# Scaling the probabilities on GpSimd before the product, in the first attention of a two-layer transformer kernel

## What was changed

The row sums are inverted one unit ahead. GpSimd multiplies the probabilities of unit i+1 by the inverse sums, in place, during unit i: first the second copy of the 64 context columns, then all 320 columns. The transposes wait for that. Since the rows are then scaled, the products of both heads with Wo add up in one accumulation per row block, and x gets two additions a unit, scaled by the gate alone.

```diff
-        def pe_wo(pe, g, i, hh):
+        def pe_wo(pe, g, i, c):
...
-            for c in range(TB):
-                pe.wait_ge(a_acc, per_g(4 * UNITS0, g) + 4 * i + 2 * hh + c + 1)
+            pe.wait_ge(a_acc, per_g(2 * UNITS0, g) + 2 * i + c + 1)
+            for hh in range(2):
                 q0 = hh * SEQ + c * P
                 for n, (o, w) in enumerate(((oT_hi, wo_hi), (oT_hi, wo_lo), (oT_lo, wo_hi))):
-                    mm = pe.matmul(wo_bank[c][:, :], o[:, q0:q0 + P], w[:, par, hh, :], start=n == 0, stop=n == 2)
-                mm.then_inc(a_wo, 1)
+                    mm = pe.matmul(wo_bank[c][:, :], o[:, q0:q0 + P], w[:, par, hh, :], start=hh == 0 and n == 0,
+                                   stop=hh == 1 and n == 2)
+            mm.then_inc(a_wo, 1)
...
-        def ve_gain(ve, g, i):
+        def ve_rec(ve, g, i):
             ve.wait_ge(a_exp, per_g(4 * UNITS0, g) + 4 * i + 4 + 2)
-            ve.reciprocal(rinv[:, :], rsum[:, i % 2, :]).then_inc(a_rec, 1)
-            ve.wait_ge(a_rec, per_g(UNITS0, g) + i + 1)
-            ve.tensor_scalar(gain[:, :], rinv[:, :], tg[:, 0:1], None, ALU.mult).then_inc(a_gain, 1)
+            ve.reciprocal(rinv[:, i % 2, :], rsum[:, i % 2, :]).then_inc(a_rec, 1)
...
-        def ve_add0(ve, g, i, hh, c):
...
-            ve.scalar_tensor_tensor(out=x_sb[:, t, :], in0=wo_bank[c][:, :], scalar=gain[:, j:j + 1],
+        def ve_add0(ve, g, i, c):
+            t = TB * (i % 4) + c
+            ve.wait_ge(a_wo, per_g(2 * UNITS0, g) + 2 * i + c + 1)
+            ve.scalar_tensor_tensor(out=x_sb[:, t, :], in0=wo_bank[c][:, :], scalar=tg[:, 0:1],
                                     in1=x_sb[:, t, :], op0=ALU.mult, op1=ALU.add).then_inc(a_acc, 1)
...
@@ ve_unit0
             ve_pT(ve, g, i, 1)
-            ve_gain(ve, g, i)
+            if not (last and i + 1 >= UNITS0):
+                ve_rec(ve, g, i + 1)
             ve_pT(ve, g, i, 2)
...
-            ve_add0(ve, g, i, 0, 0)
-            ve_add0(ve, g, i, 0, 1)
+            ve_add0(ve, g, i, 0)
...
-            ve_add0(ve, g, i, 1, 0)
-            ve_add0(ve, g, i, 1, 1)
+            ve_add0(ve, g, i, 1)
...
@@ ve_attn0
             ve_max(ve, 0, 1, 3)
+            ve_rec(ve, 0, 0)
...
-        def po_dup(po, g, i):
-
-            po.wait_ge(a_exp, per_g(4 * UNITS0, g) + 4 * i + 4 + 2)
-            po.tensor_tensor(prob[:, i % 2, :, KVL0:NCH0 * P], prob[:, i % 2, :, SEQ:KVL0],
-                             ones[:, 0:1].rearrange("p (j n) -> p j n", n=1).broadcast_to([P, 4, CTX]),
+        def po_norm(po, g, i):
+
+            po.wait_ge(a_rec, per_g(UNITS0, g) + i + 1)
+            p3, r3 = prob[:, i % 2], rinv[:, i % 2, :].rearrange("p (j n) -> p j n", n=1)
+            po.tensor_tensor(p3[:, :, KVL0:NCH0 * P], p3[:, :, SEQ:KVL0], r3.broadcast_to([P, 4, CTX]),
                              ALU.mult).then_inc(a_dup, 1)
+            po.wait_ge(a_dup, per_g(UNITS0, g) + i + 1)
+            po.tensor_tensor(p3[:, :, 0:KVL0], p3[:, :, 0:KVL0], r3.broadcast_to([P, 4, KVL0]),
+                             ALU.mult).then_inc(a_norm, 1)

         def po_unit0(po, g, i, last):
-            if not (last and i + 2 >= UNITS0):
-                po_dup(po, g, i + 2)
+            if not (last and i + 1 >= UNITS0):
+                po_norm(po, g, i + 1)
             if last and i >= 14:
                 po_ln(po, 1, i - 14)
                 po_gu(po, i - 14, i - 14)
```

More of the change, by code:

```diff
@@ L89, in flamingo_two_layers @@
         neg_half = sb(ctx, "neg_half", [P, NT])
-        ones = sb(ctx, "ones", [P, 1])
         gates = sb(ctx, "gates", [P, 4])
@@ L123, in flamingo_two_layers @@
         rsum = sb(r0, "rsum", [P, 2, 4])
-        rinv = sb(r0, "rinv", [P, 4])
-        gain = sb(r0, "gain", [P, 4])
+        rinv = sb(r0, "rinv", [P, 2, 4])
         r0.close()
@@ L222, in flamingo_two_layers @@
         a_s, a_max, a_exp = sem("a_scores"), sem("a_max"), sem("a_exp")
-        a_rec, a_gain, a_dup = sem("a_recip"), sem("a_gain"), sem("a_dup")
+        a_rec, a_norm, a_dup = sem("a_recip"), sem("a_norm"), sem("a_dup")
         a_t, a_thi, a_tlo = sem("a_pT"), sem("a_pT_hi"), sem("a_pT_lo")
@@ L429, in flamingo_two_layers @@
         x_after = (lambda eng, t: eng.wait_ge(s_x[t], 16),
-                   lambda eng, t: eng.wait_ge(a_acc, 4 * (KV0 * UNITS0 - BATCH + t // TB) + TB + t % TB + 1 + 2),
+                   lambda eng, t: eng.wait_ge(a_acc, 2 * KV0 * UNITS0 + 2 - NT + t + 1),
                    lambda eng, t: eng.wait_ge(F[0]["x"], t + 1),
@@ L494, in pe_pT @@
             if step == 0:
-                pe.wait_ge(a_dup, per_g(UNITS0, g) + i + 1)
+                pe.wait_ge(a_norm, per_g(UNITS0, g) + i + 1)
                 if i - 1 in VT_JOBS and not last:
@@ L523, in pe_pv @@
             mm.then_inc(a_pv, 1)
-        def pe_wo(pe, g, i, hh):
+        def pe_wo(pe, g, i, c):
             par = (i // 4) % 2
-            if hh == 0:
+            if c == 0:
                 if i % 4 == 0:
@@ L660, in ac_wo @@
             if pair >= 1:
-                ac.wait_ge(a_wo, per_g(4 * UNITS0, g) + 16 * (pair - 1) + 1)
+                ac.wait_ge(a_wo, per_g(2 * UNITS0, g) + 8 * (pair - 1) + 1)
             split_hi(ac, wo_hi[:, pair % 2], stage[:, n % RING, :].rearrange("p (h n) -> p h n", h=2), a_wo_hi)
@@ L668, in ac_exp @@
                 ac.wait_ge(a_t, per_g(3 * UNITS0, g) + 3 * (i - 1))
-                ac.wait_ge(a_gain, per_g(UNITS0, g) + i - 1)
+                ac.wait_ge(a_rec, per_g(UNITS0, g) + i - 1)
             ac.activation(prob[:, i % 2, j, 0:KVL0], bank_s[j % 2][:, 0:KVL0], ACT.Exp, bias=nmax[:, j:j + 1],
@@ L920, in po_attn0 @@
         def po_attn0(po):
-            po_dup(po, 0, 0)
-            po_dup(po, 0, 1)
+            po_norm(po, 0, 0)
             with po.Fori(0, KV0 - 1) as g:
@@ L1695, in _ @@
             po.memset(neg_half[:, :], -0.5).then_inc(s_half, 1)
-            po.memset(ones[:, :], 1.0).then_inc(s_half, 1)
             po.memset(ident[:, :], 0.0).then_inc(s_ident, 1)
@@ L1700, in _ @@
                              pattern=[[-1, P]], channel_multiplier=1).then_inc(s_ident, 1)
-            po.wait_ge(s_half, 2)
+            po.wait_ge(s_half, 1)
             for b in range(BATCH):
@@ L1732, in _ @@
             ac_attn0(ac)
-            ac_ffn(ac, 0, lambda eng: eng.wait_ge(a_acc, 4 * KV0 * UNITS0 + 2))
+            ac_ffn(ac, 0, lambda eng: eng.wait_ge(a_acc, 2 * KV0 * UNITS0 + 2))
             ac_attn1(ac)
@@ L1771, in _ @@
             pe_attn0(pe)
-            pe_ffn(pe, 0, lambda eng: eng.wait_ge(a_acc, 4 * KV0 * UNITS0 + 2))
+            pe_ffn(pe, 0, lambda eng: eng.wait_ge(a_acc, 2 * KV0 * UNITS0 + 2))
             pe_attn1(pe)
```

## What the kernel has to compute

```python
# first attention, latents = layernorm(x), context = ctx_4096
hidden_states = jnp.concatenate([context, latents], axis=1)
q = (latents @ Wq).reshape(b, q_len, 4, 8, 128)
k = (hidden_states @ Wk).reshape(b, kv_len, 4, 128)
v = (hidden_states @ Wv).reshape(b, kv_len, 4, 128)
scores = jnp.einsum('bqhgd,bkhd->bhgqk', q, k) * scale
attn = softmax(scores, axis=-1)
out = jnp.einsum('bhgqk,bkhd->bqhgd', attn, v).reshape(b, q_len, 32 * 128)
x = x + jnp.tanh(g_xattn[0]) * (out @ Wo)
# then: feed-forward, second attention, feed-forward
```

## The kernel as it stood

| what | value |
|---|---|
| time, median of 3 runs | 1655.86 us (1653.18 to 1657.88) |
| profiled execution, its time | 1656.82 us |
| its span in the profile | 1655.0 us |
| TensorE busy with matmuls | 1584.6 us, 96% |
| VectorE busy | 1112.0 us, 67% |
| ScalarE busy | 794.0 us, 48% |
| GpSimd busy | 449.5 us, 27% |
| mean granted clock of TensorE | 0.986 |
| additions to x of the first attention, L811 | 2 x 128 instructions, 744 and 743 ns each |

### Its profile

The page is one execution under the profiler, slowest core; times in us unless marked ns, Lnnn a source line. Parts: engine busy times, 40 slices in busy tenths (PEclk is TensorE's granted clock), DMA queues, the critical chain, the costliest instruction groups (busy, mean ns, idle before and its releaser), DMA issues.

```text
span 1655.0 us, 25129 instructions
## 1 busy us (share of the span) xinstructions
PE 1584.6 (96%) x8824; PEld 1350.6 (82%) x8824; DVE 1112.0 (67%) x1882; ACT 794.0 (48%) x1578; POOL 449.5 (27%) x313
## 2 busy tenths in 40 slices
PE   6999999999999999998999998999999999989998
PEld 5788878888788888886787887898898888877887
DVE  5677667766677667778515247888888888884232
ACT  3455444545455445554433334555554554535443
POOL 3021111211121111111344443544544454420000
PEclk8999999999999999999999997999999999999999
DMA  6000100000000000000233331111111110002232
GB/s 186 1 27 26 39 28 27 27 27 26 15 26 26 27 26 26 20 14 7 77 95 96 108 96 39 51 38 38 51 38 38 51 51 19 16 10 61 67 76 82
DMA packets 102481, 74.46 MB, mean 45 GB/s; under 512 B 33904, under 2 KB 89200, under 8 KB 102384
## 3 DMA queue, kind: packets, MB, share of 16 engines
q1 hardware_dynamic: 102384, 73.23, 15.1%
HBM read 71.12 MB, written 2.10 MB: 44 GB/s over the span
## 4 chain that ended last, share of the span: by engine, by line
PE 48%; issue 29%; DVE 12%; POOL 8%; ACT 2%; DMA 0%; DVEq 0%; POOLq 0%; SPq 0%; ACTq 0%
PE bank_a L440 11%; PE bank_s L440 7%; PE bank_t L979 5%; PE bank_o L440 5%; PE bank_s L482 3%; PE bank_b L535 3%; PE bank_t L535 3%; PE bank_t L508 2%; POOL q_rms L1624 2%; POOL wq_lo L883 2%; DVE vw_lo L1520 2%; PE bank_b L979 1%; PE bank_t L1228 1%; DVE q1T_lo L1468 1%; DVE x_sb L1526 1%
## 5 line engine op out<-in xcount | busy, mean ns | idle before, releaser
L902 POOL TENSOR_TENSOR prob<-prob,ones 128x256 f32<-128x256 f32 x64 | 39.3, 615 | 624.7 <-ACT prob L670 624.7
L670 ACT ACTIVATE prob<-bank_s,nmax 128x320 f32<-128x320 f32 x256 | 133.1, 525 | 127.8 <-DVE nmax L783 127.8
L440 PE MATMUL bank_a<-xT_hi,wq_hi 128*128 128x512 f32 (+1 forms) x512 | 180.8, 353 | 1.1 <-DVE qT_lo L793 1.1
L440 PE MATMUL bank_a<-xT_hi,wq_lo 128*128 128x512 f32 (+1 forms) x512 | 174.4, 341 | 0.0
L440 PE MATMUL bank_a<-xT_lo,wq_hi 128*128 128x512 f32 (+1 forms) x512 | 173.8, 339 | 0.0
L716 ACT ACTIVATE pT_hi<-bank_t 128x512 fp32r<-128x512 f32 x192 | 108.2, 597 | 117.9 <-PE bank_t L508 113.0
L783 DVE TENSOR_REDUCE nmax<-bank_s 128x1 f32<-128x320 f32 x256 | 115.7, 486 | 32.1 <-PE bank_s L482 32.1
L508 PE MATMUL bank_t<-ident,prob 128*128 128x128 f32 x768 | 106.9, 276 | 12.6 <-DVE pT_hi L821 6.8
L508 PEld LDWEIGHTS bank_t<-ident,prob 128*128 128x128 f32 x768 | 91.3, 141 | 33.4 <-DVE pT_hi L821 10.7
L811 DVE SCALAR_TENSOR_TENSOR x_sb<-bank_b,gain,x_sb 128x512 f32<-128x512 f32 x128 | 95.2, 744 | 20.4 <-PE bank_b L535 20.4
L440 PEld LDWEIGHTS bank_a<-xT_hi,wq_lo 128*128 128x128 f32 x512 | 96.9, 189 | 12.1
(11 more groups left out here) (238 smaller groups left out, 4765.9 us busy)
## 6 DMA issues: line engine op xcount, KB each, us to landing
stage<-in_wq SPq DMA_DIRECT2D x16, 512.0 KB, 3.7
stage<-in_wo SPq DMA_DIRECT2D x16, 512.0 KB, 3.3
stage<-in_wq1T SPq DMA_DIRECT2D x16, 512.0 KB, 3.6
stage<-in_wo1T SPq DMA_DIRECT2D x16, 512.0 KB, 3.6
stage<-in_wg0T SPq DMA_DIRECT2D x22, 256.0 KB, 2.9
stage<-in_wu0T SPq DMA_DIRECT2D x22, 256.0 KB, 3.3
stage<-in_wd0T SPq DMA_DIRECT2D x22, 256.0 KB, 3.4
stage<-in_wg1T SPq DMA_DIRECT2D x28, 128.0 KB, 2.3
```

The source lines that it names most:

```text
L440: mm = pe.matmul(out_ap, a(c), b(c), start=first and c == chunks[0] and n == 0, stop=last and c == chunks[-1] and n == len(passes) - 1)
L670: ac.activation(prob[:, i % 2, j, 0:KVL0], bank_s[j % 2][:, 0:KVL0], ACT.Exp, bias=nmax[:, j:j + 1], accum_out=rsum[:, i % 2, j:j + 1]).th ...
```

## Expected

TensorE was taken to set the pace in the first attention. Start 4.5 us plus unit 14 1.5 us less 5 us returned at the jobs gave +1 us, so 1656.5 us, range 1650 to 1664.

## Timing with the edit

About level: a run takes 0.17% more time than it did.

The kernel after took 1656.86 us in the median of 20 runs (1652.64 to 1660.10); the kernel before, run beside it on the same chips, took 1653.51 us (1649.99 to 1657.88). The ratio is 1.0017, with a 95% interval of 1.0009 to 1.0024: slower by 0.17%, some 3 us. Measured again later, the same kernel gave 1.0024 (1.0014 to 1.0035). The forecast, 1656.5 us, had started from a median of 1655.86 us for the kernel before, so it forecast a step of less than 1 us where 3 to 4 us were measured (0.17 and 0.24% of 1653.5 us). That the two totals stand 0.4 us apart is luck: the base of the forecast was 2.3 us too high, and the step 2.7 us too small.

What follows compares the result with a forecast made beforehand.

Steps and rivals of the forecast that it cites:

- within 0.3%: Whole kernel: the time after the change stays within 0.3% of the time before, at a chance of 0.61.
- The signs and places: Three places not steady: unit 0 loses 4.5 us, unit 14 of the last group 1.5 us, units with jobs return 5 us.
- the steady units keep their length: Units of the first attention: TensorE's matmuls and transposes stay as many, GpSimd's 3.6 us is hidden, about 10.5 us a unit.
- the start costs 4.5 us once: Unit 0: its late reciprocal and then 3.6 us of GpSimd make TensorE lose about 4.5 us once.
- The tail: Unit 14 of the last group: unit 15's scaling precedes the layer norm's power, moving oT_lo by 1 to 3 us, say 1.5.
- The relief at the jobs: Units with jobs for the next key and value head: fewer VectorE additions return about 5 of 11.8 us of transpose waits.
- The strongest way to the other side: Start and unit 14 each cost their full 5 us, the jobs' waits hang on ScalarE, nothing returns: about 1664 us.

## Afterwards

### Why the prediction was right

The forecast was "within 0.3%", 1656.5 us in a range of 1650 to 1664; the measured 1656.86 us is 0.17% over the kernel before. The main cause of the outcome: TensorE sets the pace in the first attention and lost nothing in the steady units, so taking 100 us of work from VectorE gave back little, 5 to 7 us over the middle of the attention, and two one-time losses, 4.9 to 5.5 us at the first unit and 2.3 to 3.1 us at the last two units (two traces of each kernel), were a little larger than that. With the first reciprocal taken earlier and the scaling of the last unit put behind VectorE's normalising passes, and the rest of the change left as it is, the kernel took 1645.07 us (5 runs), 0.4% under the kernel before. Of those 6.8 us (4.6 to 8.8 by the interval), some 3.5 are a tail shorter than it was before the change; without them the kernel would still be some 3 us faster than the kernel before, so it is the two ends that made the change slower.

The signs and places were right. Part of the close number was luck: the forecast added +1 us to a base of 1655.86 us, where the kernel before measured 1653.51 us over 20 runs, and the step was 3 to 4 us.

- That the steady units keep their length was right. They went from 10.56 to 10.54 us, and a further GpSimd pass of 2.32 us in each of 61 units left the ratio at 1.0020 and the units at 10.54 us. The scaling took 2.32 us where about 3.0 us was forecast, which changed nothing there.
- That the start costs 4.5 us once was right in place and about right in size, for an incomplete reason. The wait for GpSimd was 4.0 us, and 1.1 to 1.5 us more went because TensorE's granted clock was at the lower of its two levels in a part of unit 0 behind that wait (12.00 and 12.48 us for the unit in place of 10.94). With the first reciprocal taken earlier the kernel took 1650.65 us, 0.28% less than after, and unit 0 10.93 us at full clock.
- The tail was mis-sized. The forecast put it at 1.5 us, as a delay of the layer norm's power behind the scaling; the first pair of traces gives 4.6 us in unit 14 less 1.5 us in unit 15, so 3.1 us, and the second pair 2.3 us. The delay of the power was there (VectorE waited 2.52 us for it), but moving the power forward alone won nothing (ratio 1.0025). VectorE's two normalising passes, which read and write tiles in SBUF and no accumulation bank, are held while GpSimd runs a pass: they took 3.01 us beside one weight pass, 4.69 us beside the scaling and a weight pass, and 1.00 us with GpSimd idle. TensorE idles behind them, and its granted clock was 0.80 over unit 14, against 0.86 before. With the reciprocal of unit 15 put behind the normalising passes, and the power ahead of it, the time fell to 1652.23 us, by 4 to 5 us, and unit 14 to 11.71 us. The trace before had shown the hold: the multiplication for `gain`, over four elements a partition, took 1.58 us beside a weight pass in unit 14 and 0.23 us in unit 0. The forecast left it out.
- The relief at the jobs was forecast at 5 us, and the middle gave 6.7 and 5.4 us in the two pairs of traces; that the number came out was in good part luck. The forecast read 11.8 us of waits before the transposes as waits for VectorE, but 7.4 of them have no releaser in the profile, and 6.1 of these are the two waits at the first two turns of the loop over the heads. The wait that is VectorE's, for pT_hi, fell from 4.4 to 1.7 us (3.1 us in the second trace). What the additions gave is smaller and less sure. With four additions put back the kernel took 1658.97 us, ratio 1.0040 against 1.0017 and 1.0024 for the kernel after, so 2.6 to 3.8 us hang on the two additions, with an interval of at least 2.5 us to either side; its trace places 1.9 us of that, 1.2 in the middle and 0.7 in the last unit. Of the rest, 1.0 us is the step from 10.56 to 10.54 us in the common units, which stays with four additions; 1.5 us was chance, as the second turn of the loop took 24.11 us in one trace and 25.60 us in another of the same kernel; and some 2 us lie in the first turn, which took 23.90 us with four additions put back, but 25.90 and 27.41 us in two kernels with two additions and the same loop.
- The strongest way to the other side, a start and a tail of 5 us each with nothing returned, was half true: they cost about 5 and 2 to 3 us, and there was a return. Its total does not add up: 10 us on 1655.86 us is 1665.9 us, not 1664.

The Trainium skill has this hold in "SBUF — State Buffer", section "Who interferes with whom": VectorE and GpSimd share a pair of ports, and a VectorE copy or tensor_scalar in its two-port mode and a GpSimd instruction block each other wholly for the length of the one that started first. The traces agree: a tensor_scalar over two elements took 1.69 us in place of 0.17 us beside a scaling pass and ended with it, while in the trace of the kernel before VectorE's passes that read an accumulation bank kept their 0.69 us beside a weight pass (302.20 to 304.60 us, the passes at 302.30 and 303.03 us). In which mode the held instructions ran no trace shows.

What stays open: why the common unit became 0.02 us shorter (the additions are not it; the multiplication for `gain`, which is also gone, was not tried alone), and what TensorE waits for at the first two turns of the loop, 1.5 to 3.6 us with no releaser.

### What to carry to other kernels

Work taken from an engine off the path is worth only what waits for it there, so look for the few places where that engine comes late, and for the first and the last round, where a step put "a unit ahead" has no unit to hide in. When work moves to GpSimd, look up which VectorE instructions that read and write SBUF alone will now run beside it, small ones included, and order them so that GpSimd starts behind them; moving a GpSimd pass elsewhere may only move the hold. Here three moves of order, one before the first unit and two in the last group, made the same change 0.6% faster. And look in the trace of before for small instructions that are already far longer beside a GpSimd pass than elsewhere: here one over four elements took 1.58 us in place of 0.23 us.

### What the runs showed that was not expected

- The hold does not go by size: adding epsilon to two elements a partition was held for 1.5 us, as two passes of 512 elements were for 2.0 and 3.7 us.
- A wait of TensorE costs more than its length. Behind the 4.0 us wait in unit 0 matmuls of 512 columns went every 0.43 us for the first part of the unit, and the unit took 1.54 us longer (1.1 us in a second trace).
- At the turn of the loop over the heads TensorE waited 3.1 and 3.0 us in two executions of one kernel; in the first the granted clock stayed 1.00 over the next 10.5 us, in the second it was 0.84, and the two units took 1.5 us more.
- The first of these turns took 23.3 to 23.4 us in both traces of the kernel after, but 25.90 and 27.41 us in two kernels whose edits touch only the first unit and the last group. A relief at a turn in one pair of programs need not be the change's doing.
